# Ternary feed-forward: row sums from the residual addition, squares summed on ScalarE, a 16-bit rounding; cross-attention: GpSimd's operand splitting in two halves

**Profiler page.** The page is one execution under the profiler, slowest core; times in us unless marked ns, Lnnn a source line. Parts: engine busy times, 40 slices in busy tenths (PEclk is TensorE's granted clock), DMA queues, the critical chain, the costliest instruction groups (busy, mean ns, idle before and its releaser), DMA issues. The chain is left out here.

```text
span 1728.6 us, 26389 instructions
## 1 busy us (share of the span) xinstructions
PE 1586.3 (92%) x8780; PEld 1116.2 (65%) x8812; DVE 1273.3 (74%) x2261; ACT 945.9 (55%) x1945; POOL 734.0 (42%) x707
## 2 busy tenths in 40 slices
PE   8999998999866999998999999899898988999995
PEld 5778875566524566666667566566566766777774
DVE  6466656766878899997686684875759999767574
ACT  3222226886666676766575474663634555555642
POOL 5044164777631444534432232231233245556563
PEclk9999999999988999999999999999899999999998
DMA  6200018533020000004221121221233100000000
GB/s 219 74 1 25 1 49 214 182 118 102 23 98 1 1 1 1 1 1 125 76 74 53 55 74 38 56 74 37 88 107 94 49 1 1 1 25 25 1 25 25
DMA packets 66850, 95.73 MB, mean 55 GB/s; under 512 B 12176, under 2 KB 28688, under 8 KB 66716
## 3 DMA queue, kind: packets, MB, share of 16 engines
q1 hardware_dynamic: 60044, 81.18, 15.4%
q0 software_dynamic: 6144, 12.60, 2.8%
q10 hardware_dynamic: 528, 0.26, 0.1%
HBM read 56.25 MB, written 4.19 MB: 35 GB/s over the span
## 5 line engine op out<-in xcount | busy, mean ns | idle before, releaser
L2996 PE MATMUL bank<-fp_xT,fp_weights_values 128*128 128x512 f32 x704 | 187.4, 405 | 11.0 <-DVE fp_gate L2899 9.4
L1827 ACT ACTIVATE causal_probs<-bank,causal_neg 128x512 f32<-128x512 f32 (+3 forms) x256 | 134.5, 532 | 99.8 <-DVE causal_neg L1897 65.8
L2996 PEld LDWEIGHTS bank<-fp_xT,fp_weights_values 128*128 128x128 f32 x704 | 129.8, 190 | 56.6 <-DVE fp_gate L2899 17.4
L3023 PE MATMUL bank<-fp_wd,fp_hT 128*128 128x512 f32 x528 | 133.7, 394 | 4.6 <-DVE X L2921 3.5
L2908 DVE SCALAR_TENSOR_TENSOR fp_up<-bank,fp_weights_scales,fp_up 128x512 f32<-128x512 f32 x132 | 99.1, 751 | 43.9 <-ACT fp_up L2806 36.8
L860 DVE TENSOR_REDUCE heads_neg<-bank 128x1 f32<-128x512 f32 x128 | 86.5, 678 | 55.6 <-PE bank L911 55.6
L3023 PEld LDWEIGHTS bank<-fp_wd,fp_hT 128*128 128x128 f32 x528 | 98.5, 188 | 29.0 <-issue 6.6
L829 ACT ACTIVATE heads_probs<-bank,heads_neg 128x512 f32<-128x512 f32 x128 | 88.5, 696 | 42.8 <-DVE heads_neg L860 42.8
L1552 PE MATMUL bank<-weights_raw,ternary_qT 128*128 128x512 bf16 x433 | 104.7, 387 | 6.9 <-DVE ternary_z L1420 5.0
L1226 POOL TENSOR_TENSOR ternary_z<-ternary_z 128x1024 f32<-128x1024 f32 x16 | 37.7, 2357 | 165.4 <-DVE ternary_z L1420 165.4
L1167 POOL DMA_DIRECT2D causal_qS<-causal_qk x96 | 48.9, 516 | 135.3 <-DVE causal_qk L1159 135.2
(11 more groups left out here) (268 smaller groups left out, 4233.3 us busy)
## 6 DMA issues: line engine op xcount, KB each, us to landing
pairs_xd<-X SPq DMA_DIRECT2D x64, 128.0 KB, 2.6
pairs_cd<-in_ctx SPq DMA_DIRECT2D x64, 128.0 KB, 2.8
causal_qS<-causal_qk SPq DMA_DIRECT2D x96, 64.0 KB, 2.8
causal_qS<-causal_qk POOLq DMA_DIRECT2D x96, 64.0 KB, 2.5
causal_kS<-causal_qk SPq DMA_DIRECT2D x96, 64.0 KB, 2.9
causal_kS<-causal_qk POOLq DMA_DIRECT2D x96, 64.0 KB, 2.6
X<-in_x SPq DMA_DIRECT2D x4, 1024.0 KB, 7.9
heads_cT<-in_ctxT SPq DMA_DIRECT2D x4, 1024.0 KB, 6.0
```

Source lines behind the costliest of these rows:

```text
L1827: act.activation(probs_of(i)[:, h + one], view[:, one], ACT.Exp, bias=neg[:, G % 2, at:at + 1], accum_out=total[:, G % 2, at:at + 1]).then ...
L2996: last = pe.matmul(banks[4 + g][:], values[:, g, n % NI, of], xT[:, part, g], start=part == 0, stop=part == 1)
L3023: last = pe.matmul(banks[t][:], hT[:, n % SLOTS, a, t * P:(t + 1) * P], wd[:, c, i], start=i == 0 and k == 0, stop=i == NI - 1 and k == 2)
```

**Starting point.**

| what | before |
|---|---|
| time, median of 3 (lowest, highest) | 1730.44 us (1727.53, 1731.41) |
| profiled execution: time, span | 1730.36 us, 1728.6 us |
| busy over the span: TensorE, VectorE, ScalarE, GpSimd | 92%, 74%, 55%, 42% |
| granted TensorE clock, mean | 0.98 |
| 350 to 400 us (cross-attention), busy of 50 us: TensorE, VectorE, ScalarE, GpSimd | 49.06, 35.09, 40.65, 37.34 us |
| 640 to 680 us (ternary), busy of 40 us: TensorE, VectorE, ScalarE, GpSimd | 38.42, 37.97, 27.89, 20.22 us |
| 550 to 600 us (ternary, first tiles), busy of 50 us: TensorE, VectorE | 41.93, 44.12 us |

**Computes.**

```python
def _layernorm(x, axis=-1, eps=1e-05):
    m = jnp.mean(x, axis=axis, keepdims=True)
    v = jnp.var(x, axis=axis, keepdims=True)
    return (x - m) / jnp.sqrt(v + eps)

def act_quant(x, bits=8):                      # EPS = 1e-5
    qb = float(2 ** (bits - 1))
    scale = qb / jnp.clip(jnp.max(jnp.abs(x), axis=-1, keepdims=True), EPS)
    return jnp.clip(jnp.round(x * scale), -qb, qb - 1) / scale
...
    gate, up = bitlinear(x, w_gate), bitlinear(x, w_up)      # bitlinear(x, w) = act_quant(x) @ weight_quant(w).T
    return h_bitlinear(jax.nn.silu(gate) * up, w_down)       # the same after a Walsh-Hadamard transform of 2048
...
    x = _layernorm(x + _L0_xattn_ref(x, ctx_2048, ctx_2048, L0_xattn_gamma), axis=-1)
    x = _layernorm(x + _L0_ffn_ref(x, L0_ffn_w_gate, L0_ffn_w_up, L0_ffn_w_down), axis=-1)
```

**Change tried.** In the ternary stage the addition of a tile also writes each row's sum. For tiles 0 to 12 VectorE's `bn_stats` and `bn_aggr` go; ScalarE takes the squared distances (`Square`, with their sum) between its second `silu` and the copy of `yT`, and GpSimd makes variance and shift from the two sums. Whole numbers of `y` are written by ScalarE as 16-bit floats into the buffer of `yq`, so VectorE's `round_y` reads 16 bits in place of 32; the wait for `y_turned` moves from `round_y` to `shift_y`, and `keep_y` loses its wait. In the cross-attention stage `stack` is cut into `highs` and `lows`, and the addition of pair g - 1 stands between them, where the addition of pair g stood behind both.

```diff
+ROUND16 = 1.5 * 2.0 ** 10
...
+class SumNorm(TileNorm):
...
+    def square(self, act, b, t):
+        if not 0 <= t < self.plain:
+            return
+        i = t % NT
+        wait_tile(act, self.summed, b, t)
+        act.activation(self.distance[:], self.tile(b, t), ACT.Square, bias=self.sum_of(t), scale=-float(self.X.shape[3]),
+                       accum_out=self.squares[:, i:i + 1]).then_inc(self.squared, 1)
+
+    def root(self, pool, b, t):
...
+        if t < self.plain:
+            wait_tile(pool, self.squared, b, t)
+            pool.tensor_scalar(self.var[:, i:i + 1], self.squares[:, i:i + 1], float(self.X.shape[3]) ** -3, LN_EPS, ALU.mult,
+                               ALU.add).then_inc(self.var_ready, 1)
+        else:
+            pool.wait_ge(self.averaged, t - self.plain + 1)
+            pool.tensor_scalar(self.var[:, i:i + 1], self.mean_var[:, i, 1:2], LN_EPS, None, ALU.add).then_inc(self.var_ready, 1)
+        wait_tile(pool, self.var_ready, b, t)
+        pool.tensor_tensor(self.rstd[:, i:i + 1], self.var[:, i:i + 1], self.power[:, 0:1], ALU.pow).then_inc(self.rstd_ready, 1)
+
+    def shift(self, pool, b, t):
...
+        pool.tensor_scalar(self.var[:, i:i + 1], self.sum_of(t), self.rstd[:, i:i + 1], -1.0 / self.X.shape[3], ALU.mult,
+                           ALU.mult).then_inc(self.shift_ready, 1)
...
     def stack(self, pool, g):
+        self.highs(pool, g)
+        self.lows(pool, g)
+
+    def highs(self, pool, g):
...
         pool.tensor_scalar(xS, xd, 1.0, 1.0, ALU.mult, ALU.mult).then_inc(self.high_x, 1)
+
+    def lows(self, pool, g):
...
-            for g in range(PAIRS):
+            for g in range(PAIRS + 1):
                 if g + 2 < PAIRS:
-                    stack(g + 2)
+                    pool.wait_ge(scores_ready, (g + 1) * TILES)
+                    pairs.highs(pool, g + 2)
                 if g == 0:
                     past.norm.root(pool, B - 1)
-
+                if g:
+                    add(g - 1)
+                if g + 2 < PAIRS:
+                    pairs.lows(pool, g + 2)
                 norm.root(pool, 0, g - 2)
-                add(g)
-            norm.root(pool, 0, PAIRS - 2)
...
+        y16 = yq[:].bitcast(F16)
...
-        norm = TileNorm(m, X, norm_tiles)
+        norm = SumNorm(m, X, norm_tiles, TILES - 3)
...
                     act.wait_ge(y_ready, CH * t + c + 1)
-                    if 0 < t < LAST:
-                        act.wait_ge(yq_ready, t)
...
-                act.activation(y_of(t), y_of(t), ACT.Copy, scale=rate_y[:, t % NT:t % NT + 1], bias=ROUND).then_inc(y_shifted, 1)
+                if t:
+                    act.wait_ge(y_turned, 2 * t)
+                act.activation(y16, y_of(t), ACT.Copy, scale=rate_y[:, t % NT:t % NT + 1], bias=ROUND16).then_inc(y_shifted, 1)
...
                 silus(t, 0)
                 silus(t, 1)
+                norm.square(act, 0, t - 4)
                 keep_yT(t - 3)
...
-                                         op0=ALU.mult, op1=ALU.add).then_inc(norm.summed, 1)
+                                         op0=ALU.mult, op1=ALU.add,
+                                         accum_out=norm.sum_of(t) if t < norm.plain else None).then_inc(norm.summed, 1)
...
                 dve.wait_ge(y_shifted, t + 1)
-                if t:
-                    dve.wait_ge(y_turned, 2 * t)
-
-                dve.tensor_scalar(yq[:], y_of(t), ROUND + QB - 1, ROUND, ALU.min, ALU.subtract).then_inc(yq_ready, 1)
+
+                dve.tensor_scalar(yq[:], y16, ROUND16 + QB - 1, ROUND16, ALU.min, ALU.subtract).then_inc(yq_ready, 1)
...
                 add_down(t - 3)
-                norm.statistics(dve, 0, t - 3)
                 round_y(t - 2)
```

More of the change, by code:

```diff
@@ L224, in scale, with __init__, sum_of, statistics @@
                           ALU.subtract, ALU.mult).then_inc(self.normed, 1)
+class SumNorm(TileNorm):
+    def __init__(self, m, X, tiles, plain):
+        TileNorm.__init__(self, m, X, tiles)
+        self.plain = plain
+        self.sums, self.squares = m.sbuf("sums", [P, NT]), m.sbuf("squares", [P, NT])
+        self.distance = m.sbuf("distance", [P, X.shape[3]], BF16)
+        self.squared = m.sem("squared")
+    def sum_of(self, t):
+        return self.sums[:, t % NT:t % NT + 1]
+    def statistics(self, dve, b, t):
+        i, n = t % NT, t - self.plain + 1
+        wait_apart(dve, self.power_set, (self.summed, b * NT + t + 1))
+        dve.bn_stats(self.stats[:, i, :], self.tile(b, t)).then_inc(self.measured, 1)
+        wait_apart(dve, self.power_set, (self.measured, n))
+        dve.bn_aggr(self.mean_var[:, i, :], self.stats[:, i, :]).then_inc(self.averaged, 1)
+    def square(self, act, b, t):
[6 more added lines that the diff above has]
+    def root(self, pool, b, t):
+        if not there(b, t):
+            return
+        i = t % NT
+        if t < self.plain:
[8 more added lines that the diff above has]
+    def shift(self, pool, b, t):
+        if not there(b, t):
+            return
+        i = t % NT
+        wait_tile(pool, self.rstd_ready, b, t)
+        pool.tensor_scalar(self.var[:, i:i + 1], self.sum_of(t), self.rstd[:, i:i + 1], -1.0 / self.X.shape[3], ALU.mult,
+                           ALU.mult).then_inc(self.shift_ready, 1)
 def rows(ap):
@@ L693, in stack @@
     def stack(self, pool, g):
-        xd, cd, xS, cH, cL = (tile[:, g % 2] for tile in (self.xd, self.cd, self.xS, self.cH, self.cL))
+        self.highs(pool, g)
+        self.lows(pool, g)
+    def highs(self, pool, g):
+        xd, cd, xS, cH = (tile[:, g % 2] for tile in (self.xd, self.cd, self.xS, self.cH))
         pool.wait_ge(self.loaded[g % 2], 128 * (g // 2 + 1))
@@ L699, in stack @@
         pool.tensor_scalar(xS, xd, 1.0, 1.0, ALU.mult, ALU.mult).then_inc(self.high_x, 1)
+    def lows(self, pool, g):
+        xd, cd, xS, cH, cL = (tile[:, g % 2] for tile in (self.xd, self.cd, self.xS, self.cH, self.cL))
         pool.wait_ge(self.high_c, g + 1)
@@ L791, in _ @@
             pool.wait_ge(norm.power_set, 1)
-            def stack(g):
-                pool.wait_ge(scores_ready, (g - 1) * TILES)
-                pairs.stack(pool, g)
             def add(g):
@@ L1383, in _ @@
                 then.w_highs(act, n)
+            norm.square(act, 0, LAST - 3)
             keep_yT(LAST - 2)
@@ L1515, in _ @@
             peaks(LAST - 1)
-            norm.statistics(dve, 0, LAST - 3)
             add_down(LAST - 2)
```

**Outcome.** Run time stayed within half a per cent, down by 0.25%.

The changed kernel takes 1724.23 us (median of 8 runs, 1722.51 to 1728.46), against 1729.97 us before (median of 8, 1726.84 to 1731.41). The medians lie 5.7 us apart and the means of the same runs 4.5 us. The ratio is 0.9975, with a 95% interval of 0.9963 to 0.9987: about 4.3 us faster, and between 2.2 and 6.4 us. The profiled execution of the changed kernel is its fastest run (span 1720.7 us), so the two traces lie 7.9 us apart, more than the kernels do on average.

A forecast was written before the change was run, and what follows sets the result against it. The prediction took TensorE as nearly full in both stages, with a loop through GpSimd holding the cross-attention. Its terms, -3.2 - 1.5 + 1.2 = -3.5 us, gave 1727.0 us, range 1720 to 1732.

The forecast's parts named there:

- 3.2 us gained in the cross-attention: Cross-attention: TensorE's wait for GpSimd's stack, 0.23 us a pair, is taken back in 14 pairs, 3.2 us.
- 1.5 us gained in the first ternary steps: First ternary steps, where VectorE also rounds weights and is the busier engine: its shorter work gains 1.5 us.
- 1.2 us lost to the square: Ternary steps: ScalarE's square with its sum overhangs a 0.62 us hole by about 0.1 us; 12 steps, 1.2 us lost.
- the loop through GpSimd in the cross-attention: Cross-attention: stack, TensorE's scores, VectorE's product and GpSimd's addition close a loop of about 13.0 us a pair; moving the addition opens it.
- VectorE's relief in the steady ternary steps: Steady ternary steps: VectorE loses 1.5 us a tile, little of it on the path; ScalarE's yT copies end TensorE's idle time.
- The forecast's way to end slower: Ternary steps: square overhangs by 0.4 us, later variance delays ScalarE's scaling; 8 us lost against 3.2 us, 1735 us; slower 0.14.

**Why the prediction was right.**

It forecast 1727.0 us, 3.5 us faster, from three terms: 3.2 us gained in the cross-attention, 1.5 us gained in the first ternary steps, 1.2 us lost to the square. The kernel took 1724.23 us where 1729.97 us was measured before beside it, ratio 0.9975 (0.9963 to 0.9987).

**The main cause is the loop through GpSimd in the cross-attention, and it was named.** TensorE's first scores of a pair waited for GpSimd's stack, VectorE's product waited for TensorE, GpSimd's addition waited for that product, and the next stack stood behind the addition: 13.13 us a pair. With GpSimd's three copies that make the high halves ahead of the addition the loop is shorter than TensorE's own work, and a pair takes 12.63 us. This change alone gave ratio 0.9976 (0.9967 to 0.9986), about as much as the whole; the ternary change alone gave 0.9996 (0.9985 to 1.0007). With just one copy of 1.05 us ahead of the addition the pair was also 12.63 us and the ratio 0.9976: moving 1.05 us out of a loop that is 0.5 us too long is enough, and moving three times as much brings no more.

**The size of that term was too small.** The prediction took TensorE's shown wait, 0.23 us a pair, as what can be gained, 3.2 us in 14 pairs; a pair became 0.50 us shorter, and the stage 5.0 to 5.7 us, by three traces with the old order of GpSimd and three with the addition moved. The wait began earlier than the profile showed: ahead of it stood four transposes with a modelled span of 0.60 us, and with the wait gone the next matmul started 0.35 us after them, where it was 0.83 us. The difference of the starts, 0.48 us, is the wait. It could be read before the change: after the next four transposes, where nothing was waited for, the kernel before started its matmul 0.36 us after them. The Trainium skill, on the page "Perfetto Trace Analysis", section "Tensor Engine Instruction (MATMUL, LD_WEIGHTS)", says that the profiler estimates a matmul's end from its size. By that rule idle time between two matmuls may be shown too short; the trace agrees, 0.23 us shown against 0.48 us gained.

**That VectorE's relief in the steady ternary steps gains nothing was right.** VectorE was busy for 37.97 of 40 us there, nearly as long as TensorE with 38.42 us; now it is 35.45 us of 40, and the step is 17.78 us in every kernel, with the statistics and the 32-bit rounding or without them. TensorE's idle time there, 4.3 us in nine steps, is ended by ScalarE's copies of yT, and it stayed at 4.3 us. The 0.53 us of each rounding and the statistics turned into VectorE's waiting for ScalarE, 9.2 us ahead of nine roundings against 0.3 us.

**The square was forecast to cost 1.2 us and cost nothing that the steady steps show.** The forecast let the square and its sum overhang by 0.1 us, in 12 steps (there are 13 squares), a hole of 0.62 us that ScalarE had ahead of its copies of yT, the turned y. The square takes 0.71 us, but the next activation on ScalarE began 0.72 us after the square's start, and the copies of yT began 0.64 us after TensorE began to turn y, as before. The records of one activation and the next overlap by about 0.1 us in the kernel before as well (the copies of yT end at 662.24, the next activation begins at 662.13), which the forecast left out: the hole was 0.62 us of idle time plus that overlap.

**The gain in the first ternary steps, forecast at 1.5 us, is 0.53 us.** The forecast took VectorE, which also rounds weights there, for the busier engine, and counted its savings as gained. The traces before and after part by 1.6 us in these two steps, but the steps took 44.02 and 45.55 us in two kernels with the same ternary code: in a stretch of each, after long idle times of TensorE, its granted clock stood at half for a longer or shorter time. Without the two stretches the first step takes 16.96 us in all three kernels with the old ternary code and 16.42 or 16.43 us in all three with the new rounding, with VectorE's statistics kept in one of them and gone in two; the second takes 16.67 or 16.68 us in all six. The 0.53 us is the first rounding, from 1227 to 694 ns, for which TensorE waits there (4.84 us before, 4.30 us with the rounding alone). The statistics gave nothing. The ternary change alone is worth 0.7 us by its ratio, with an interval from 2.6 us faster to 1.2 us slower, which agrees.

The forecast was right in the mechanism of its main term. The time came out 2.8 us under the forecast, inside its range of 1720 to 1732 us, because that term was too small. Its two other errors, 1.2 us lost that was not and about 1 us gained that was not, nearly cancel, and that is luck. By the traces the three terms are worth 5.5 to 6.2 us together, inside the interval of the ratio (2.2 to 6.4 us). The forecast gave a chance of 0.52 to more than 0.2% of gain; the ratio is 0.9975, but its interval reaches to 0.9987, so the runs do not settle on which side of 0.2% the change lies. The forecast's way to end slower, the square's overhang and a late variance, did not happen: in one step of the trace after, GpSimd's shift ended at 655.62 and ScalarE's scaling, which needs it, began at 656.91.

An addition behind the whole stack, and not between its halves, was not tried. By the program VectorE takes the statistics of the added tile in the same pair, so it might then wait for it; no run shows this.

**What to carry to other kernels.**

Where an engine with spare time (GpSimd was busy for 37 of 50 us) sits in a loop with the fullest one, walk the loop once from instruction to instruction and compare its length with the fullest engine's own work: work that doesn't depend on the awaited result goes ahead of the wait, and only as much of it is needed as closes the difference. Size a wait on TensorE from the starts of its matmuls, not from the idle time shown between them. A busy VectorE was no limit here while TensorE's idle time was all ended by another engine; its savings turned into waits. Before two traces are compared in one stage, look at the granted clock behind TensorE's long idle times and take those stretches out: here one of them differed by 1.1 us between two kernels with the same code, and the gain was 0.53 us.

**What was not expected of the hardware.**

- TensorE can be shown busy for 98% of a stretch (49.06 of 50 us) and still do the same pair 3.8% faster (13.13 to 12.63 us), because spans of transposes hide part of a wait.
- VectorE's two-operation rounding of 2048 elements took 694 ns from 16-bit floats, in place, and 1227 ns from 32-bit ones, both to bf16. The Trainium skill's page "VectorE: DVE Perf Modes", section "The perf-mode tier table (the rule you actually need)", gives 693 ns from bf16 and 1227 ns from fp32 for `tensor_scalar` with 2048 elements; the traces agree, with another 16-bit float in place of bf16.
- The row sum that the addition leaves cost VectorE one more instruction of 83 ns, where ScalarE's reading of its sum is recorded with 190 ns.
- After an idle time of under 5 us TensorE's granted clock was 0.50 for the next 5 us in some executions and only for part of them in others, with the same program in that stage: 5.82 to 6.95 us for the same work. After 6.5 us idle the same down projection took 4.56 to 5.85 us.
